# A decoder's attention over heads: first norm and queries ahead of the values, the queries' DRAM round trip in ScalarE's queue, the routing tables behind it

### Which function is being tuned?

```python
def _layernorm(x, axis=-1, eps=1e-05):
    m = jnp.mean(x, axis=axis, keepdims=True)
    v = jnp.var(x, axis=axis, keepdims=True)
    return (x - m) / jnp.sqrt(v + eps)
...
    def _L1_xattn_ref(q, k, v, Wq, bq, Wk, bk, Wv, bv, Wo, bo):
        ...
        NUM_HEADS = 16
        HEAD_DIM = D_MODEL // NUM_HEADS
        b, s, _ = q.shape
        Q = (q @ Wq + bq).reshape(b, s, NUM_HEADS, HEAD_DIM)
        K = (k @ Wk + bk).reshape(b, s, NUM_HEADS, HEAD_DIM)
        V = (v @ Wv + bv).reshape(b, s, NUM_HEADS, HEAD_DIM)
        score = jnp.einsum('bsid,bsjd->bsij', Q, K) / np.sqrt(HEAD_DIM)
        w = jax.nn.softmax(score, axis=-1)
        attn = jnp.einsum('bsij,bsjd->bsid', w, V).reshape(b, s, D_MODEL)
        return attn @ Wo + bo
...
    x = x + _L1_attn_ref(_layernorm(x, axis=-1), ...)
    x = x + _L1_xattn_ref(_layernorm(x, axis=-1), ctx_1024, ctx_1024, ...)
    x = x + _L1_ffn_ref(_layernorm(x, axis=-1), ...)
```

### What was edited?

In SyncE's program the store and fetch of k go out one behind the other once k is staged, then those of v, and the second group's context behind them; the store and fetch of q are issued by ScalarE. TensorE's order becomes k, the turns of the norm, the first half of v, both halves of q, the second half of v; it was k, v, turns, q. VectorE's order becomes norm statistics, the mask values for `kd[0]`, norm, the mask for `qd[0]`, k, turn, the second group's statistics, q, v, the second norm, the masks of `kd[1]` and `qd[1]`, and only then the constant tables of the routing (`blocks`, `ones`, the zeroed counters, the padding), which stood first. GpSimd computes the first norm's scale ahead of the zeroing of `vd` and the iota. ScalarE takes k, turn, v, q, and then issues q's DMAs. The set of operations and their sizes stay as they were.

```diff
@@ -909,19 +909,18 @@
             context(0)
-            for m, w in enumerate("kv"):
-                sp.wait_ge(S["first_act"], m + 1)
-                sp.wait_ge(S["first_dve"], m + 1)
-                out(w, 0)
+            sp.wait_ge(S["first_act"], 1)
+            sp.wait_ge(S["first_dve"], 1)
+            out("k", 0)
+            sp.wait_ge(S["spread_dve"], 1)
+            back("k", kd[0], 0)
+            sp.wait_ge(S["first_act"], 3)
+            sp.wait_ge(S["first_dve"], 4)
+            out("v", 0)
+            sp.wait_ge(S["spread_pool"], 1)
+            back("v", vd, 0)
             context(1)
             sp.wait_ge(S["spread_dve"], 4)
-            back("k", kd[0], 0)
-            sp.wait_ge(S["spread_pool"], 1)
-            back("v", vd, 0)
-            sp.wait_ge(S["first_act"], 4)
-            sp.wait_ge(S["first_dve"], 4)
-            out("q", 0)
-            back("q", qd[0], 0)
             for g in range(NG):
...
@@ -957,13 +956,14 @@
                 op.then_inc(S["zeroed"] if r < U - 1 else S["same"], 1)
+            pool.wait_ge(K["s"]["weights"], 16 * K["n_weights"])
+            norm_pool(pool, S, B, K, 0)
             pool.memset(vd[:], 0.0).then_inc(S["spread_pool"], 1)
             pool.iota(block_i[:], pattern=[[0, 1]], base=0, channel_multiplier=P).then_inc(MS["iotas"], 1)
-            pool.wait_ge(K["s"]["weights"], 16 * K["n_weights"])
             pool.wait_ge(K["s"]["cleared"], 16 * 2 * NG)
-            for g in range(2):
-                norm_pool(pool, S, B, K, g)
-                bias_pool(pool, S, xs, W["bo"], g)
+            bias_pool(pool, S, xs, W["bo"], 0)
+            norm_pool(pool, S, B, K, 1)
+            bias_pool(pool, S, xs, W["bo"], 1)
             for a in range(2):
...
@@ -1070,33 +1070,36 @@
 
+            def first(w, bank, uses):
+                dve.wait_ge(S["first_full"], uses)
+                projected(w, 1, bank[:].rearrange("p j n -> p (j n)")).then_inc(S["first_dve"], 1)
+
+            norm_stats(dve, S, B, xs, 0)
+            dve.wait_ge(S["same"], 1)
+            dve.tensor_reduce(row[:], same[:], AX.X, ALU.max).then_inc(S["row"], 1)
+            dve.wait_ge(S["row"], 1)
+            dve.tensor_scalar(other[:], same[:], row[:], 1e30, ALU.subtract, ALU.mult).then_inc(S["other"], 1)
+            dve.wait_ge(S["other"], 1)
+            dve.tensor_copy(eights(kd[0]), spread(other[:])).then_inc(S["spread_dve"], 1)
+            norm_apply(dve, S, B, xs, 0)
+            dve.tensor_copy(eights(qd[0]), spread(same[:])).then_inc(S["spread_dve"], 1)
+            dve.wait_ge(K["s"]["weights"], 16 * K["n_weights"])
+            dve.wait_ge(S["bq"], 1)
+            first("k", sc[1], 2)
+            dve.wait_ge(S["first_full"], 4)
+            turned_half(py[:].rearrange("p j n -> p (j n)"), 1).then_inc(S["first_dve"], 1)
+            norm_stats(dve, S, B, xs, 1)
+            first("q", tp[1], 7)
+            first("v", sc[3], 8)
+            norm_apply(dve, S, B, xs, 1)
+            dve.tensor_copy(eights(kd[1]), spread(other[:])).then_inc(S["spread_dve"], 1)
+            dve.tensor_copy(eights(qd[1]), spread(same[:])).then_inc(S["spread_dve"], 1)
             dve.wait_ge(MS["iotas"], 1)
             dve.tensor_copy(M["blocks"][:], block_i[:])
             dve.memset(M["ones"][:], 1.0)
             for n in ("cnt", "cap", "after", "ends"):
                 dve.memset(M[n][:], 0.0)
             route_padding(dve, M, L)
-            dve.wait_ge(S["same"], 1)
-            dve.tensor_reduce(row[:], same[:], AX.X, ALU.max).then_inc(S["row"], 1)
-            dve.wait_ge(S["row"], 1)
-            dve.tensor_scalar(other[:], same[:], row[:], 1e30, ALU.subtract, ALU.mult).then_inc(S["other"], 1)
-            norm_stats(dve, S, B, xs, 0)
-            dve.wait_ge(S["other"], 1)
-            dve.tensor_copy(eights(kd[0]), spread(other[:])).then_inc(S["spread_dve"], 1)
-            dve.tensor_copy(eights(qd[0]), spread(same[:])).then_inc(S["spread_dve"], 1)
-            dve.wait_ge(K["s"]["weights"], 16 * K["n_weights"])
-            norm_apply(dve, S, B, xs, 0)
-            dve.tensor_copy(eights(kd[1]), spread(other[:])).then_inc(S["spread_dve"], 1)
-            dve.tensor_copy(eights(qd[1]), spread(same[:])).then_inc(S["spread_dve"], 1)
-            dve.wait_ge(S["bq"], 1)
-            for m, w in enumerate("kvtq"):
-                dve.wait_ge(S["first_full"], 2 * m + 2)
-                op = turned_half(py[:].rearrange("p j n -> p (j n)"), 1) if w == "t" else \
-                    projected(w, 1, {"k": sc[1], "v": sc[3], "q": tp[1]}[w][:].rearrange("p j n -> p (j n)"))
-                op.then_inc(S["first_dve"], 1)
-                if w == "t":
-                    norm_stats(dve, S, B, xs, 1)
-                    norm_apply(dve, S, B, xs, 1)
             taken(("t", 1, 1))
...
@@ -1177,11 +1180,18 @@
             act.wait_ge(S["bq"], 1)
-            for m, w in enumerate("kvtq"):
-                act.wait_ge(S["first_full"], 2 * m + 1)
-                op = turned_half(mx[:], 0) if w == "t" else \
-                    projected(w, 0, {"k": sc[0], "v": sc[2], "q": tp[0]}[w][:].rearrange("p j n -> p (j n)"))
+            for w, bank, uses in (("k", sc[0], 1), ("t", mx, 3), ("v", sc[2], 5), ("q", tp[0], 6)):
+                act.wait_ge(S["first_full"], uses)
+                op = turned_half(mx[:], 0) if w == "t" else projected(w, 0, bank[:].rearrange("p j n -> p (j n)"))
                 op.then_inc(S["first_act"], 1)
+            act.wait_ge(S["first_act"], 4)
+            act.wait_ge(S["first_dve"], 3)
+            act.dma_start(dram["q"].rearrange("(c p) t -> p c t", p=P), staged["q"][:]).then_inc(S["q_out"], 16)
+            act.wait_ge(S["q_out"], 16)
+            act.wait_ge(S["spread_dve"], 2)
+            for r in range(U):
+                act.dma_start(qd[0][32 * r:32 * r + HD, :, :], dram["q"].rearrange("(h d) t -> d h t", d=HD)[:, :, r * P:(r + 1) * P]
+                              ).then_inc(S["q_in"], 16)
             taken(("t", 1, 0))
...
@@ -1307,18 +1317,24 @@
             pe.wait_ge(S["ctx_in"], 16)
-            for w, banks in (("k", sc[0:2]), ("v", sc[2:4])):
-                for c in range(KC):
-                    project(w, c, banks[c][:].rearrange("p j n -> p (j n)")).then_inc(S["first_full"], 1)
+            def first(w, c, bank):
+                project(w, c, bank[:].rearrange("p j n -> p (j n)")).then_inc(S["first_full"], 1)
+
+            for c in range(KC):
+                first("k", c, sc[c])
             for half, bank in enumerate((mx[:], py[:].rearrange("p j n -> p (j n)"))):
                 pe.wait_ge(S["normed"], 2 * half + 2)
                 turn(half, bank, B["xn"]).then_inc(S["first_full"], 1)
-            pe.wait_ge(S["first_act"], 3)
-            pe.wait_ge(S["first_dve"], 3)
+            first("v", 0, sc[2])
+            pe.wait_ge(S["first_act"], 2)
+            pe.wait_ge(S["first_dve"], 2)
             for c in range(KC):
-                project("q", c, tp[c][:].rearrange("p j n -> p (j n)")).then_inc(S["first_full"], 1)
+                first("q", c, tp[c])
+            first("v", 1, sc[3])
             for half in range(2):
                 chunk(("t", 1, half))
+            pe.wait_ge(S["first_act"], 4)
+            pe.wait_ge(S["first_dve"], 4)
             score(0)
```

### What did one profiled run look like?

The page is one execution under the profiler, slowest core; times in us unless marked ns, Lnnn a source line. Parts: engine busy times, 40 slices in busy tenths (PEclk is TensorE's granted clock), DMA queues, the critical chain, the costliest instruction groups (busy, mean ns, idle before and its releaser), DMA issues. The chain is left out here.

```text
span 1489.4 us, 28721 instructions
## 1 busy us (share of the span) xinstructions
PE 1068.3 (72%) x8703; PEld 818.1 (55%) x8704; DVE 859.6 (58%) x2011; ACT 665.2 (45%) x2339; POOL 706.2 (47%) x835
## 2 busy tenths in 40 slices
PE   3787688865299999992788962988774102999970
PEld 1554466653178888881566641666563101888750
DVE  1553567655156655542788753666866880556873
ACT  1221577741045454541566632765641331555540
POOL 2776355532678500003676542434366784006775
PEclk9898899975589999996999996999975555999985
DMA  8324233300244311103100005555423672668973
GB/s 284 88 71 134 69 123 127 128 1 24 89 131 139 106 42 56 42 29 105 29 29 18 11 15 99 94 92 99 72 102 95 197 245 87 184 190 250 268 218 101
DMA packets 129947, 159.43 MB, mean 107 GB/s; under 512 B 13840, under 2 KB 106318, under 8 KB 129856
## 3 DMA queue, kind: packets, MB, share of 16 engines
q1 hardware_dynamic: 115008, 119.68, 28.6%
q0 software_dynamic: 14848, 38.59, 8.3%
HBM read 88.72 MB, written 72.88 MB: 109 GB/s over the span
## 5 line engine op out<-in xcount | busy, mean ns | idle before, releaser
L2312 POOL DMA_INDIRECT se_got<-back,m_place x96 | 99.9, 1041 | 122.2 <-DMA back<-se_yr 93.8
L1174 ACT ACTIVATE ha_p<-ha_sc,ha_nm 128x128 f32<-128x128 f32 x256 | 91.7, 400 | 80.0 <-PE ha_tp L1292 48.0
L951 POOL TENSOR_TENSOR ha_p<-ha_p,ha_rz 128x512 f32<-128x512 f32 x64 | 65.8, 1050 | 117.9 <-DVE ha_rz L1000 117.9
L446 POOL DMA_INDIRECT sa_got<-back_rows,place x32 | 32.9, 1027 | 176.4 <-POOLq L33 167.6
L1790 DVE TENSOR_TENSOR gb_hb<-gb_ph,sp_b 128x512 f32<-128x512 f32 x92 | 63.6, 692 | 85.2 <-PE gb_ph L1874 83.3
L609 ACT ACTIVATE sa_p<-sa_sc,sa_nm 128x128 f32<-128x128 f32 x256 | 91.1, 392 | 35.0 <-DVE sa_nm L490 32.0
L609 ACT ACTIVATE xa_p<-xa_sc,xa_nm 128x128 f32<-128x128 f32 x256 | 91.2, 393 | 27.0 <-PE xa_tp L694 15.8
L1874 PE MATMUL gb_ph<-gb_xh,sp_wh 128*128 128x256 bf16 x368 | 101.0, 275 | 0.7 <-issue 0.7
L1874 PE MATMUL gb_ph<-gb_xl,sp_wh 128*128 128x256 bf16 x368 | 101.1, 275 | 0.0
L1874 PE MATMUL gb_ph<-gb_xh,sp_wl 128*128 128x256 bf16 x368 | 101.0, 274 | 0.0
L437 POOL TENSOR_TENSOR xa_p<-xa_p,xa_rz 128x512 f32<-128x512 f32 x64 | 65.1, 1044 | 66.8 <-DVE xa_rz L494 66.8
(11 more groups left out here) (441 smaller groups left out, 3383.2 us busy)
## 6 DMA issues: line engine op xcount, KB each, us to landing
sent<-sp_zero SPq DMA_DIRECT2D x8, 2048.0 KB, 7.9
se_xr<-sent SPq DMA_DIRECT2D x64, 256.0 KB, 3.3
back<-se_yr SPq DMA_DIRECT2D x64, 256.0 KB, 3.4
m_stage<-in_L_ffn_w SPq DMA_DIRECT2D x32, 384.0 KB, 4.7
sp_stage<-in_L_ffn_w SPq DMA_DIRECT2D x32, 256.0 KB, 2.6
sp_stage<-in_L_ffn_w POOLq DMA_DIRECT2D x32, 256.0 KB, 3.0
sent_rows<-sp_zero SPq DMA_DIRECT2D x1, 5888.0 KB, 19.2
gb_xr<-sent_rows SPq DMA_DIRECT2D x23, 256.0 KB, 3.1
```

The lines of the kernel that those rows point to most:

```text
L951: pool.tensor_tensor(p[:, b], p[:, b], rz[:, b, :].unsqueeze(2).to_broadcast([P, 4, P]), ALU.mult).then_inc(S["scaled"], 1)
L1174: op = act.activation(p[:, b, j, :], sc[b][:, j, :], ACT.Exp, bias=nm[:, b, j:j + 1], accum_out=z[:, b, j:j + 1])
L2312: pool.indirect_dma_start(out=got[:, t, c, :], out_offset=None, in_=M["back"][0:2 * done[k] * P, :], in_offset=bass.IndirectOffsetOnAxis(a ...
```

### How long did it take before?

| what | us |
|---|---|
| median of 3 runs (lowest to highest) | 1491.17 (1490.27 to 1492.56) |
| the profiled execution: its own time | 1491.76 |
| the profiled execution: its span | 1489.4 |
| of the span: everything ahead of this stage | 0 to 882 |
| of the span: this stage ahead of its first scores | 882 to 922 |
| of the span: this stage behind them, to about its end | 922 to about 1110 |
| of the span: the expert layer | to 1489.4 |
| TensorE's matmuls busy between 882 and 922 | 16.16 |
| VectorE busy between 882 and 922 | 17.67 |

### What was predicted before the run?

No engine but a serial chain of projections, stores and fetches bounds the time, the first scores waiting for the last fetch of the queries; 5.3 + 6 - 2 = 9.3 us less, so 1482 us, range 1478 to 1488 us.

### Faster or slower?

New time over old: 0.994, so faster.

The changed kernel takes 1482.00 us (median; 1477.18 to 1482.89) against 1490.27 us (1487.14 to 1492.56) for the kernel before beside it: a ratio of 0.994, with a 95% interval of 0.9923 to 0.9956. That is about 8 us, or 0.6%, faster. The profiled execution's span is 1479.8 us, in place of 1489.4.

A forecast was written before the change was run, and what follows sets the result against it.

The forecast's parts named there:

- First term: Ahead of the first scores: q, projected ahead of the values, is staged near 899.5 us instead of 904.9, taking away 5.3 us.
- Second term: Store of q: 10.0 us in line behind the fetches of keys and values, expected about 4 us, so 6 us less.
- Third term: Fetch of q, 6.9 us to the scores: shares DMA engines with v's store and fetch and the second context, adding 2 us.
- The way to the other side: v's transfers slow q's four fetches threefold, to 21 us, and values delay the second step: about 1495 us; slower: 0.03.

### Why was the prediction right?

Its range of 1478 to 1488 us held the measured 1482.0 us. The chain that it named is the one at work, and its three terms came out near their sizes. But one term was too large, two owe part of their fit to luck, and one reason given was not the one at work. Times "into the stage" are counted from the start of this attention stage in the same trace.

**The cause.** The kernel is faster because the first group's queries reach the scores 8.2 us earlier (31.6 us into the stage in place of 39.9), and the larger part of that is the order of the transfers: q's store and fetch now go ahead of v's and of the second group's context. With the kernel before changed in nothing but that order, in SyncE's own program, the first scores started 6.6 us earlier (33.3 us in place of 39.9) and the ratio was 0.9969 (0.9959 to 0.998), which is 3.0 to 6.1 us of the total, where the whole change has 6.6 to 11.5. In the changed kernel with all transfers in SyncE's queue, putting v's ahead of q's instead of behind moved the scores from 28.6 to 36.8 us and the ratio from 0.992 (0.989 to 0.995) to 0.997 (0.9952 to 0.9988). There the new order of the projections won nothing at q's store, which was issued 22.9 us into the stage, against 23.0 in the kernel before: an early q is of use only if its transfers may leave early. How much of the crowd in front of q's store was v's and how much the context's, no run separates.

**What bounds it: right.** The claim was that the scores wait for the last fetch of the queries and not for an engine. TensorE's wait ahead of the first scores ended with that fetch before (16.94 us) and after (5.26 us).

**First term, q staged 5.3 us earlier: right in size, in part by luck.** q's store was issued 23.0 us into the stage before and 17.7 us after, 5.3 us less (the two times that the prediction subtracts differ by 5.4). It counted 12.5 us for k, the turns and q on TensorE. In the changed kernel's trace these took 11.0 us, and 1.7 us went to the first half of v, which stands ahead of q in TensorE's new order and which the sum did not name. Two things more are in the 5.3 us, of opposite sign. TensorE's clock rose late in this trace, as it had in the trace that the prediction was worked from (granted 0.57 and 0.56 in the second half of k's matmuls), so that the eight matmuls for k took 6.63 us where the same ones took 5.07 us in another trace; in kernels with the same order and an early rise, the store was issued at 15.9 to 16.2 us. And the prediction had only said of the routing tables that they now fall in idle time. That they had stood ahead of the norm was a cost of its own: put back, with GpSimd's zeroing and iota, they held the store back by 2.3 us against a trace with about the same clock, and by 0.5 us against the changed kernel's own.

**Second term, q's store 6 us shorter: right in kind, 1 us too large, and wrong about the queue.** The store took 10.0 us before and 5.0 us after, not 4. The prediction had k's fetch start 5 us earlier and be nearly through when q's store comes. It started 4.0 us earlier, and the store came 5.3 us earlier, so the store was issued only 3.1 us behind the first part of that fetch and waited for its end. The DMA view of the changed kernel from 897.5 to 899 us, behind the store's issue at 897.50, has one packet of the store (q10 is ScalarE's queue, q1 SyncE's):

```profile
q1 hardware_dynamic: 329, 0.16, 126.7%
q10 hardware_dynamic: 1, 0.00, 1.4%
```

In the kernel before with q's transfers ahead of v's, where k's fetch lay 4.7 us ahead, the store landed in 3.2 us. The prediction said that the store stood in line behind the fetches of k and v, and it did, but ScalarE's queue is not what let it out. With q's transfers moved to that queue and nothing else changed, the store still took 9.3 us, the scores started at 39.9 us as before, and the ratio was 0.9995 (0.9976 to 1.0014). What counted was that q was issued first. The Trainium skill, "DMA: Bandwidth & Descriptors", section "Issuing engines are not separate DMA queues", says that spreading DMAs over engines saves only issue time; the measured ratio agrees. The same page, "Queues, rings and completion order", says that each engine goes round-robin between the queue rows it has work for. No such turns show in this crowd: from 907 to 912 us SyncE's queue moved 1313 packets and ScalarE's none, with a store issued on it at 906.76 us. Whether the engines had that store's work at hand by then, the trace does not show; for the time of the store the measurement decides.

**Third term, q's fetch 2 us longer: right in size, and only in part for its reason.** From its first issue to the scores it took 6.9 us before and 9.0 us after. With v's store, and behind it the second context, held back until q was in, it took 7.7 us, so sharing with them is 1.3 us of it; what makes up the other 0.7 us was not separated, so the fit of the size is in part luck. Holding v back did not pay: the first use of v then waited 1.25 us, and of a lead of 2.9 us at the scores 0.3 us was left at the stage's last fetch.

**The sum and its way to the end.** 5.28 + 4.99 - 2.04 = 8.23 us, where 9.3 was forecast, and 8.2 us is what the scores moved. The term that missed is the second. The last fetch of the stage came 10.1 us earlier, so nothing behind gave the lead back, as the prediction said; the medians differ by 8.3 us. The values are first read 10.7 us behind the first scores, where it said some 12, and TensorE did not wait for them.

**The way to the other side** was that v's traffic slows the fetch of q to 21 us. It took 9.0 us. v's first fetch was issued 1.3 us after q's first, and the two shared the engines only for a part of the time: from 904 to 906 us only ScalarE's queue, which carries q, moved packets, and from 906 to 909 us both did.

### What carries over to other kernels?

Where several transfers feed one start, issue them in the order in which they are first read, and hold back those that are read later; a new order within one queue, with q's transfers ahead of v's and the next group's context, won 6.6 us here at the scores, and a second queue with the old order nothing. A store's time from issue to landing tells whether it is large or late: 2.8 us alone and 10.0 us for the same 512 KB show a line in front of it. A single trace can also mislead by more than a microsecond: the same matmuls took 5.07 or 6.63 us here, by when the clock rose, so look at such a group before a small lead is put down to an edit. And look at what stands ahead of the first work of a stage, constant tables and a zeroing among it, once the rest of the chain is short enough to meet it.

### What did the runs show of the hardware?

- In the crowd ahead of the first scores DMAs of the two queues were served roughly in the order of their issue, not side by side. With q's transfers moved to ScalarE's queue and nothing else changed, ScalarE's store, issued at 906.76 us, moved nothing for over 5 us, while SyncE's earlier fetches ran. Where both queues had fetches issued within about 3 us of one another, they did share: in the changed kernel from 906 to 909 us, the DMA view has

```profile
q10 hardware_dynamic: 349, 0.16, 64.5%
q1 hardware_dynamic: 325, 0.16, 61.3%
```

  Where between issue and engine the line forms, no run here shows.

- The fetches into the split layout move about half as fast as the stores: 0.63 MB in 5 us (127 GB/s) with the engines full, against 222 GB/s from 913 to 915 us, with the engines 83% busy, where mainly q's store ran. Both are from the kernel before with q's transfers in ScalarE's queue. So 512 KB of such a fetch hold the engines longer than 512 KB of a store.

- The four normalising operations on VectorE took 3.66 us in the changed kernel, where GpSimd's zeroing of `vd` ran beside them:

```profile
884.10 1.80 POOL L961 MEMSET ha_vd<- 128x2048 f32 x1
884.17 3.66 DVE L75 TENSOR_SCALAR ha_n_xn<-xs,ha_n_mv,ha_n_rs 128x256 f32<-128x256 f32 x4 [0.92 <-POOL ha_n_rs L88]
```

  They took 2.20 us where the zeroing was over by then (with tables and zeroing ahead of the norm again). The Trainium skill, "SBUF — State Buffer", section "Who interferes with whom", says that VectorE in its two-port modes and GpSimd contend for a shared pair of ports, and that the one that issues first has it for its whole instruction while the other is blocked. The difference of 1.46 us is in line with it; in which mode VectorE ran, the trace does not show. It cost nothing in this trace, as TensorE's matmuls for k ended 2.8 us after the norm.
